# Four graph layers on one core: the barrier after the semaphore clears between parts

**Profile.** The page is one execution under the profiler, slowest core; times in us unless marked ns, Lnnn a source line. Parts: engine busy times, 40 slices in busy tenths (PEclk is TensorE's granted clock), DMA queues, the critical chain, the costliest instruction groups (busy, mean ns, idle before and its releaser), DMA issues. The chain is left out here.

```text
span 12051.7 us, 102675 instructions
## 1 busy us (share of the span) xinstructions
PE 4687.5 (39%) x20741; PEld 3092.3 (26%) x20741; DVE 7889.2 (65%) x18080; ACT 2695.3 (22%) x6163; POOL 7717.0 (64%) x8043
## 2 busy tenths in 40 slices
PE   7988851979997788771000000000000000000000
PEld 2445431865556555571000000000000000000000
DVE  8876646557773577687676767667666676655548
ACT  1433322222222222232111111111111111111331
POOL 6537760757772477506676767667676676767665
PEclk9988875559997899895555555555555555555555
DMA  3211124441114311262222222222222222333223
GB/s 93 86 47 43 27 21 119 91 88 27 26 26 100 70 25 25 48 168 60 49 52 49 52 49 52 47 49 52 49 52 49 49 51 53 78 89 104 68 82 121
DMA packets 913987, 748.41 MB, mean 62 GB/s; under 512 B 683659, under 2 KB 686860, under 8 KB 913612
## 3 DMA queue, kind: packets, MB, share of 16 engines
q1 hardware_dynamic: 652844, 486.95, 14.2%
q0 software_dynamic: 257152, 259.02, 12.8%
q10 hardware_dynamic: 3744, 0.19, 0.0%
HBM read 391.39 MB, written 354.17 MB: 62 GB/s over the span
## 5 line engine op out<-in xcount | busy, mean ns | idle before, releaser
L315 POOL DMA_INDIRECT round_g<-h_tab,round_ix x3920 | 3698.7, 944 | 1890.2 <-issue 1708.7
L2131 PE MATMUL round_pC<-round_sc,round_A 128*128 128x64 f32 x560 | 184.7, 426 | 4844.3 <-DVE round_sc L2203 4844.3
L1840 PE MATMUL conv_pU<-spl,conv_zT 128*128 128x320 f32 (+2 forms) x4704 | 1541.1, 457 | 52.1 <-DVE conv_cmb L1960 49.4
L2131 PEld LDWEIGHTS round_pC<-round_sc,round_A 128*128 128x128 f32 x560 | 140.2, 311 | 4888.9 <-issue 4888.9
L2200 DVE TENSOR_TENSOR round_msg<-round_g,round_pW 128x896 f32<-128x896 f32 x280 | 471.1, 1682 | 1055.4 <-DMA round_g<-h_tab,round_ix 1055.4
L1840 PEld LDWEIGHTS conv_pU<-spl,conv_zT 128*128 128x128 f32 (+2 forms) x4704 | 827.2, 196 | 463.3 <-issue 246.5
L1797 POOL DMA_INDIRECT mx_n<-conv_rows,conv_nx x784 | 766.6, 978 | 265.2 <-issue 237.4
L2145 ACT ACTIVATE round_pF<-round_same 128x896 f32<-128x896 f32 x281 | 259.1, 922 | 1848.0 <-DVE round_sc L2203 1836.4
L1790 POOL DMA_INDIRECT conv_g<-y_rows,conv_ix x392 | 393.3, 1003 | 407.8 <-DMA conv_ix<-src_d 267.4
L1884 ACT ACTIVATE conv_zT<-conv_pZ 128x256 f32<-128x256 f32 x784 | 299.2, 382 | 1449.7 <-PE conv_pZ L1830 1449.4
L429 POOL DMA_INDIRECT r_rows<-m_rr,pos_src x392 | 386.4, 986 | 333.9 <-ACT m_rr L595 213.6
(11 more groups left out here) (375 smaller groups left out, 14156.7 us busy)
## 6 DMA issues: line engine op xcount, KB each, us to landing
h_tab<-round_rows SPq DMA_DIRECT2D x280, 448.0 KB, 2.6
round_g<-h_tab,round_ix POOLq DMA_INDIRECT x3920, 2.6
mx_n<-bysrc_empty SPq DMA_DIRECT2D x56, 448.0 KB
n_conv_ga<-mx_n SPq DMA_DIRECT2D x56, 448.0 KB, 3.6
pair_sums<-sum_rows SPq DMA_DIRECT2D x28, 896.0 KB
sum_g<-r_rows SPq DMA_DIRECT2D x28, 462.0 KB, 3.9
x_rows<-n_net_o SPq DMA_DIRECT2D x28, 455.0 KB, 3.5
xd_rows<-bysrc_gx SPq DMA_DIRECT2D x28, 448.0 KB
```

What stands on the lines that cost most here:

```text
L315: pool.indirect_dma_start(out=dst[:, t, :], out_offset=None, in_=table, in_offset=bass.IndirectOffsetOnAxis(ap=idx[:, t:t + 1], axis=0)).t ...
L1840: x = t_.matmul(pU[par].rearrange("p j o -> p (j o)"), zT[par][0:w, k, :], splw[0:w, k, :], start=(k == 0), stop=(k == 2))
```

**Old kernel.**

- time, median of 3 runs: 12052.57 us (12051.91 to 12059.8)
- profiled execution: 12053.59 us, span 12051.7 us
- VectorE busy: 7889.2 us (65%)
- GpSimd busy: 7717.0 us (64%)
- TensorE busy, matmul: 4687.5 us (39%)
- ScalarE busy: 2695.3 us (22%)

**Task.**

```python
edge_index = jnp.stack([src, dst])
x = _layernorm(x + _L0_gnn_ref(x, edge_index, edge_attr_64, ...))  # edge network, segment mean, node network
x = _layernorm(x + _L1_gnn_ref(x, edge_index, edge_attr_2, ...))   # two spline convolutions with segment max
x = _layernorm(x + _L2_gnn_ref(x, edge_weight, ..., src, dst))     # ten rounds of sparse product, norm, tanh
x = _layernorm(x + _L3_gnn_ref(x, edge_index))                     # normalized sum over neighbours
```

**Change tried.**

`end_phase` no longer puts a barrier after the clears. The numbers of the part that has just been cleared are kept in `cleared` and are given back one part later, at the next `end_phase`, so that the part in between runs on other numbers. The barrier at the end of each block stays.

```diff
-    lent = []
+    lent, cleared = [], []
...
     def end_phase():
 
+        for s in cleared:
+            nc.release_semaphore(s)
+        cleared[:] = lent
         for s in lent:
             nc.gpsimd.sem_clear(s)
-        nc.all_engine_barrier()
-        for s in lent:
-            nc.release_semaphore(s)
         lent.clear()
```

**After the run.** Run time went down by 0.67%.

The kernel after takes 11973.44 us in the median (11965.8 to 11986.18), against 12056.18 us of the kernel before in the same measurement (12051.91 to 12060.71). The ratio is 0.9933, with a 95% interval of 0.9918 to 0.9948: about 80 us less, 0.67%. The profiled span fell from 12051.7 to 11971.2 us, by 80.5 us.

A forecast was written before the change was run, and what follows sets the result against it. Between parts no engine's arithmetic was taken to bound the kernel: the engines wait at the second barrier for GpSimd's drain. The sum was 12052.6 - 76.8 + 2 = 11978 us, with 11964 to 12002 in 8 cases of 10.

The forecast's parts named there:

- GpSimd's drain holds the other engines: At the second barrier, L116: the others wait for GpSimd's drain, 4611 ns median, 9196 at most, not for the clears.
- the wait is wholly on the path: SyncE's 76.8 us in 15 waits at L116 all count, since every part begins with SyncE's loads and nothing else is in flight.
- The size of the clears: Clears ahead of the drain at the second barrier: 124 of 44 ns each, about 5.5 us for all parts.
- the clears would fit under the next part's loads: At a part's start: some eight clears, 0.4 us, fit under the 4.3 us that the first gather waits for indices.
- the 2 us that the prediction allowed: Added for the last part's clears ending the program and for parts where GpSimd is wanted at once: some 2 us.
- The way in which it would have been slower: Drain returns in full before each part's first gather, plus 5.5 us of clears: about 12058 us; slower by over 0.2%: 0.01.
- the 12000 us that the prediction gave to that case: If the drain returns before first gathers, 4.3 us of index load would still hide most, leaving the time near 12000 us.
- One argument for this: Against the drain's return before first gathers: GpSimd had been without a gather for tens of microseconds before it, 38.91 us idle.

**Why the prediction was right, and where a term was off.**

The main cause of the outcome is the drain of GpSimd inside the second barrier. With the barrier kept but its drains left out, the kernel took 11993.48 us against 12050.52 us before: 57.0 of the roughly 80 us, and the nine long drains of the trace before sum to 57.6 us. The clears that no engine now waits for are most of the rest: with the barrier and its drains in place and only the clears moved behind it, the time fell by 12.6 us, and SyncE was held 16.3 us less. The intervals of the times leave the two shares open, 31 to 71 us and 4 to 27 us; the sharper evidence is for how long SyncE was held at the second barrier: 76.8 us before, 17.7 us without the drains and 60.5 us without the clears.

- That GpSimd's drain holds the other engines, not the meeting itself, was right: it was read from a drain of 7 ns on SyncE against 4611 ns on GpSimd in the same barrier. The Trainium skill ("VectorE: DVE Perf Modes", "The DRAIN you can't avoid") gives the drains that the runtime adds around a kernel, on all five engines, as about 12 ns. The drains here are the barrier's own; the medians of SyncE, ScalarE, VectorE and TensorE, 7 to 19 ns, are of that order, and GpSimd's behind indirect DMAs, 4.6 to 9.2 us, are not.
- That the wait is wholly on the path was right, as far as the noise lets one see. SyncE was held for 76.8 us, and the span fell by 80.5 us. Part by part in the two traces, from the first clear to the next part's first load or the program's end, it was 80.0 us in all before and 2.7 us after, 77.3 us less. The parts themselves add up to 11971.8 us before and 11968.6 us after, with single ones up to 9.2 us shorter (the sort by source) or 6.9 us longer (the node network). With the second barrier kept and GpSimd's drains placed early, the sort by source was as short (693.0 us, against 692.1 us after the change and 701.3 us before), so this isn't the change. The repeats of the kernel after go from 11965.8 to 11986.18 us. That the median came within 5 us of the 11978 us forecast is therefore luck in part.
- The size of the clears was off. The prediction counted 124 of 44 ns, 5.5 us in all and 0.4 us a part. The trace's line for the clears says x248, and read part by part it has 6 to 27 clears in each part, 248 in all; they start 64 to 77 ns apart and take 16.8 us. The 124 at the end of that line counts only every second of them, and 44 ns is how long one lasts, not how far apart two are. The sum wasn't hurt, since it was taken from the whole held time of 76.8 us, in which the clears are contained. What was wrong is that the drain alone makes up the wait: about a fifth of it was clears.
- That the clears would fit under the next part's loads was right even at their true size. The longest row of them takes 1.9 us, and the nearest first gather comes 4 us after the barrier, except in the node network, where it comes after 2.5 us behind 7 clears of 0.5 us. One other operation of GpSimd stands near a barrier, an iota in the second table builder: it ran right behind 13 clears, 0.9 us after the part's first load, and the part took 43.2 us, 44.4 us before. At the very end the clears cost the 0.8 us from 11970.4 to 11971.2, inside the 2 us that the prediction allowed.
- The way in which it would have been slower, the drain's work returning in front of the next gather, isn't what happens: the first gather of the last part follows its index load by 4.13 us, 4.26 us before, and in none of the nine parts with indirect DMAs does the first one follow the part's first load more than 1.1 us later than before. What its return costs was measured by a drain on GpSimd alone, with no barrier: 11994.54 us, near the 12000 us that the prediction gave to that case.
- One argument for this failed. The prediction held it against a return that GpSimd had been idle for tens of microseconds ahead of the drain (38.91 us in the timeline, which also contains the drain itself; the drain began 29.8 us after the last gather). Idle time doesn't shorten it: it took 4.6 us right behind the last gather as well as 17.4, 29.8 and 193 us after it. The time stays away in the kernel after because no drain is left that takes it.

**What to carry to other kernels.**

A barrier costs what its slowest engine does inside it: look at each engine's drain and not at the median alone, since here nine of fifteen were long, and those were the parts with indirect DMAs. Where, as here, each part already waits for its own transfers, a meeting by semaphores without the drain gets most of the gain, and semaphore numbers that are given back one part later get the clears off the path too. A total wait (the 76.8 us of SyncE at one line) is a safer term for a sum than a product of a count and a duration.

**What the runs showed of the hardware.**

A drain of GpSimd after indirect DMAs took a fixed time that doesn't age: 4.6 us whether it came right behind the last gather or 193 us later, and a second drain behind it took 41 ns. It returned to the nanosecond in kernels with different surroundings (4611, 6897 and 9196 ns in the kernel before, in the one with the clears moved, and in the one with the drain alone). Its length doesn't follow the number of indirect DMAs: 392 of them left 4.6 us in four parts, 196 left 6.9 us, 784 left 6.9 or about 8.05 us, and 3920 left 9.2 us. The nine lengths lie within 1% of 4, 6, 7 and 8 times 1.15 us. What sets them wasn't tried and stays open, as does what GpSimd does in that time.
